# Gated cross-attention and mixture of experts: seven pairs of batches per turn of the attention loop instead of two

## The diff under test

The constant `TURN`, the number of pairs written out per turn, goes from 2 to 7. The loop then makes two turns of seven pairs in place of seven turns of two. The pairs, their steps and their order are the same on every engine, and so is the code ahead of the loop and behind it.

```diff
-TURN = 2
+TURN = 7
```

## The program it belongs to

```python
# x (32, 100, 512), ctx (32, 361, 256); Wq 512x2048, Wk and Wv 256x2048, Wo 2048x512
# 16 heads of 128; 32 experts, 4 picked per token, inner size 256
q = rmsnorm((layernorm(x) @ Wq) in heads, gq);  k = rmsnorm((ctx @ Wk) in heads, gk);  v = ctx @ Wv
attn = softmax(q k^T / sqrt(128))
x = x + tanh(g_xattn) * ((attn v) @ Wo)
# the experts, on the rows of the new x
logits = layernorm(x) @ gate_w.T + gate_b;  top 4, softmax over the four
gate = min(rows @ w_gate[e] + b_gate[e], 7);  up = clip(rows @ w_up[e] + b_up[e], -7, 7)
y = sum over the four of weight * (((up + 1) * gate * sigmoid(1.702 * gate)) @ w_down[e] + b_down[e])
x = x + tanh(g_ffn) * y
```

## Baseline

| | |
|---|---|
| time, median of 3 (lowest to highest) | 3680.46 us (3673.99 to 3681.26) |
| the profiled execution: its time / its span | 3675.85 us / 3674.0 us |
| PE busy | 3412.6 us, 93% of the span |
| DVE, ACT, POOL busy | 1867.8, 1589.0, 1434.2 us |
| mean granted TensorE clock | 0.978 |
| instructions in the span | 65124 |
| transfer queues that carry instructions (q8, q14) | 168 packets, 2.75 MB and 105 packets, 0.85 MB |
| share of PE, and of "issue", in the chain of work that ended last | 83%, 4% |

### Profiler output for the unedited kernel

The page is one execution under the profiler, slowest core; times in us unless marked ns, Lnnn a source line. Parts: engine busy times, 40 slices in busy tenths (PEclk is TensorE's granted clock), DMA queues, the critical chain, the costliest instruction groups (busy, mean ns, idle before and its releaser), DMA issues.

```text
span 3674.0 us, 65124 instructions
## 1 busy us (share of the span) xinstructions
PE 3412.6 (93%) x21016; PEld 2125.1 (58%) x21017; DVE 1867.8 (51%) x3576; ACT 1589.0 (43%) x3366; POOL 1434.2 (39%) x1336
## 2 busy tenths in 40 slices
PE   2699999999999999999999999999379999999998
PEld 1466766666676676666667666676254444444443
DVE  4756565565655656566565555656582222222222
ACT  2455555554555555455555555555102222222222
POOL 1234434343343434334343343433414444444444
PEclk9899999999999999999999999999679999999999
DMA  4010000100010000010000000000125565665441
GB/s 155 14 22 13 18 23 18 22 13 18 14 26 19 17 18 13 18 26 14 22 13 18 23 18 22 13 13 12 28 68 106 126 158 135 172 156 124 75 71 31
DMA packets 115780, 173.26 MB, mean 47 GB/s; under 512 B 18066, under 2 KB 66816, under 8 KB 115508
## 3 DMA queue, kind: packets, MB, share of 16 engines
q0 software_dynamic: 30000, 63.66, 9.3%
q1 hardware_dynamic: 79203, 93.41, 9.1%
q10 hardware_dynamic: 6304, 12.58, 0.9%
HBM read 129.61 MB, written 48.35 MB: 48 GB/s over the span
## 4 chain that ended last, share of the span: by engine, by line
PE 83%; DVE 6%; issue 4%; POOL 2%; DMA 2%; ACT 1%; SPq 0%; DVEq 0%; POOLq 0%; ACTq 0%
PE ps_k L1406 13%; PE ps_s L1601 12%; PE ps_a L1350 11%; PE ps_a L1458 9%; PE ps_w L1436 7%; PE ps_a L1375 7%; PE ps_s L1450 7%; PE ps_a L1549 4%; PE ps_k L1623 3%; PE ps_w L1623 3%; PE ps_a L1502 2%; PE ps_w L1570 2%; POOL rk L677 1%; PE ps_s L1599 1%; ACT kn L892 1%
## 5 line engine op out<-in xcount | busy, mean ns | idle before, releaser
L664 POOL TENSOR_TENSOR probs<-probs,p_inv 100x722 f32<-100x722 f32 x256 | 354.9, 1389 | 764.0 <-DVE p_inv L1101 763.9
L1406 PE MATMUL ps_k<-wk_sb,ctxT 128*128 128x512 f16 x2304 | 587.0, 382 | 0.0
L858 ACT ACTIVATE probs<-ps_s,s_bias,rq 100x361 f32<-100x361 f32 x512 | 333.1, 654 | 397.4 <-DVE s_bias L1094 396.4
L1601 PE MATMUL ps_s<-w_ring,xT_tile 128*128 x1056 | 491.2, 608 | 0.0
L1458 PE MATMUL ps_a<-pT,ctx 128*128 128x400 f16 (+1 forms) x2304 | 412.2, 332 | 38.0 <-DVE ctxT L1020 38.0
L1436 PE MATMUL ps_w<-wo_sb,oT 128*100 128x512 f16 x1536 | 376.9, 382 | 1.2 <-DVE oT L1111 1.2
L1105 DVE SCALAR_TENSOR_TENSOR pT<-ps_a,pT 128x400 f16<-128x400 f32 (+1 forms) x384 | 207.5, 568 | 321.9 <-ACT pT L868 321.9
L755 POOL DMA_INDIRECT out<-o_tile,scatter_now x132 | 211.1, 1599 | 405.0 <-issue 296.2
L1450 PE MATMUL ps_s<-kT,qT 128*100 128x361 f32 x1024 | 357.3, 470 | 3.4 <-ACT probs L858 3.4
L1310 DVE TENSOR_SCALAR g_min<-ps_s 128x256 f32<-128x256 f32 x132 | 56.0, 425 | 591.2 <-PE ps_s L1601 591.2
L674 POOL TENSOR_SCALAR k_se<-k_ss,epsk 128x12 f32<-128x12 f32 x128 | 41.1, 321 | 798.9 <-DVE k_ss L1135 682.4
(11 more groups left out here) (212 smaller groups left out, 5200.4 us busy)
## 6 DMA issues: line engine op xcount, KB each, us to landing
w_ring<-in_L_ffn_w_gate SPq DMA_DIRECT2D x32, 512.0 KB, 4.1
w_ring<-in_L_ffn_w_up SPq DMA_DIRECT2D x32, 512.0 KB, 5.1
w_ring<-in_L_ffn_w_down SPq DMA_DIRECT2D x32, 512.0 KB, 6.0
ctx_whole<-in_ctx SPq DMA_DIRECT2D x32, 256.0 KB, 2.8
x_in<-in_x SPq DMA_DIRECT2D x32, 200.0 KB
x1xn<-in_x SPq DMA_DIRECT2D x32, 200.0 KB
out<-x1xn SPq DMA_DIRECT2D x32, 200.0 KB
xn_rows<-x1xn SPq DMA_DIRECT2D x32, 200.0 KB
```

The lines of the kernel that those rows point to most:

```text
L664: pool.tensor_tensor(pr, pr, p_inv[:, parity, 2 * hp:2 * hp + 2].unsqueeze(2) .broadcast_to([SQ, 2, SK]), ALU.mult).then_inc(probs_ready, 1)
L858: act.activation(probs[:, (l - lag) % 2, h, :], ps_s[0:SQ, j, 0:SK], ACT.Exp, bias=s_bias[:, hp, j:j + 1], scale=rq[:, g, h, r:r + 1], acc ...
L1406: last = mm(ps_k[:, t, :], ctxT16[:, slot, CC * xp + c, 128 * t:128 * t + 128], wk16[:, l % NG, c, W_HALF[wp], :], start=(c == 0 and (xp, ...
L1601: last = mm(ps_gu[:, r, :], xT_tile[:, r, c, :], wr[:, ds(w + c * 2 * F, 2 * F)], start=False, stop=(c == MC - 1))
```

## On the chip

New time over old: 0.9953, so close to no change.

| | before | seven pairs per turn |
|---|---|---|
| time, median (lowest to highest) | 3678.71 us (3673.99 to 3681.26) | 3661.15 us (3657.8 to 3663.66) |
| ratio, with its 95% interval | | 0.9953 [0.9943, 0.9964] |
| profiled execution: its time / its span | 3675.85 / 3674.0 us | 3663.66 / 3661.9 us |
| instructions in the span | 65124 | 65049 |
| instruction packets on q8 | 168 | 157 |

The account below looks back on a forecast made before the run. TensorE was taken to bound the attention, its matmuls busy 150.8 us of each 153.5 us pair. 3680.5 us less 22.5 us for five jumps gives 3658 us; the prediction was 3657 us, range 3649 to 3667.

Parts of the forecast that it names:

- the instruction stream is fetched anew from the top: At the attention loop's jump back: TensorE's six idle pauses, about 3.05 us each, 18.3 us in all, are instruction fetch.
- The clock's part: Attention pairs after some jumps: granted clock 0.50 right after one, that pair taking 159.56 us where another took 157.01.
- The price of 4.5 us per jump: Attention loop: six longer pairs exceed 153.5 us by 27 us in total, 4.5 us each, clock included.
- All engines pause together, and all of the pause is on the path: At the loop's jump: all engines pause together, and PE has nothing to catch up with, so all the pause counts.
- nothing is given back, the experts' part is untouched: Outside the removed jumps: no loss; seams in straight code run in 153.50 and 153.60 us, experts' part untouched.
- 22.5 us: Attention loop: the gain from five of six jumps taken away, between 21 and 24 by which jump stays.
- 3658 us: Whole kernel: the sum 3680.5 us less 22.5 us; the stated prediction was 3657 us.
- The way to a slower kernel: Attention loop: longer body fetched worse, 13 seams at 4.5 us each, giving 3712 us; slower given chance 0.02.

## Afterwards

### Why the prediction was right, and where it was a size off

**The main cause: the jump of the loop stops TensorE, and five of six such stops are gone.** TensorE's stream sets the time of the attention; in a pair of 153.5 us it is busy for 150.8 us. In the kernel before it stood idle for 2.9 to 3.3 us at each jump back, with nothing to wait for, and the pair was 3.2 to 6.1 us longer; over the six jumps that was 27.0 us. With seven pairs per turn one jump is left, at 4.7 us in the profiled execution, and the same 14 pairs take 2153.7 us instead of 2176.0 us. The count of jumps settles it: with 13, 6, 1 and 0 jumps the pairs took 2208.1, 2176.0, 2153.7 and 2147.0 us, and the kernel 3715.8, 3679, 3661 and 3652 us. That TensorE's own jumps count most was shown by giving the engines different loops: with TensorE alone still at two pairs per turn the kernel took 3683.6 us, no faster than before, and with TensorE alone at seven pairs 3668.0 us, 11 us faster.

**What the pause is.** The prediction said that the instruction stream is fetched anew from the top, and the rows bear it out. The queue q8 carries instructions in packets of 16.4 KB (168 packets, 2.75 MB). It had 188, 168, 157 and 149 packets with 13, 6, 1 and 0 jumps, and 157 and 168 where only TensorE's loop was at seven or at two. So q8 follows TensorE's stream, and between the kernels with 13, 6 and 1 jumps every jump adds 2.2 to 2.9 packets though no more work is done (the kernel without a jump also has fewer instructions, so its 149 is no measure of one). The turn's own bookkeeping is no rival for the pause: five jumps fewer save 75 instructions on all engines together. The times of the packets say more. In the profiled executions of all kernels with jumps there are 28 pauses of TensorE at its own jump, of 2.7 to 3.3 us. In every one of them exactly one q8 packet starts, 0.1 to 0.7 us after TensorE fell idle; it takes 0.9 to 1.4 us, and TensorE resumes 1.6 to 1.9 us after its end. In the seven pauses in which TensorE waited for VectorE after a jump of the other engines alone, no q8 packet starts. The Trainium skill, "Runtime: NRT & Kernel Launch", section "Instruction fetch mechanics", says that fetching ahead is purely sequential, in blocks of 16 KiB, and that a branch taken to a target outside the two blocks at hand forces a fetch before the engine can go on. The trace agrees on the size of a block and on a fetch in each pause. What fills the 1.6 to 1.9 us behind the packet is in no row.

**The clock's part.** The prediction put the dearer jumps down to the clock, and that held. Over the same 28 jumps there is no overlap: where the granted clock stayed at 1.00 the pair was 2.9 to 3.5 us longer, about the pause alone, with TensorE busy for 151.0 us; where it fell around the end of the pause, to 0.50 to 0.67 in some stretch of 4 us (0.50 is 1.2 GHz), the pair was 4.3 to 6.1 us longer, and the same matmuls kept TensorE busy for 152.3 to 154.0 us. The pause went with a drop three times of six before, nine of thirteen with one pair per turn, six of six with TensorE alone at two, not at the one jump with TensorE alone at seven, and both times in the two profiled executions of the changed kernel. When it falls and when not stays open. The price of 4.5 us per jump was taken from six jumps of one execution, three of them with a drop. Over the 13 jumps with one pair per turn it came out at 4.5 us again; over the six of TensorE alone, all with a drop, it was 5.4 us.

**All engines pause together, and all of the pause is on the path.** For the change as a whole this held. It hid that the engines' jumps have different prices. With seven pairs in TensorE's stream alone the kernel took 3668.0 us: it gained 11 us, not the 17.6 us of the full change. The pairs show it better: they took 14.0 us less than before, where the full change gave 22.3 us. The others' six jumps made six pairs 1.5 to 1.7 us longer, 9.6 us in all, of which TensorE waited 8.3 us for VectorE, whose evictions of TensorE's results came late after its own jump (TensorE's one jump cost 3.4 us there, with no clock drop, and 4.7 us in the full change). While TensorE itself stands still this is hidden, so the two costs do not add up: the others' jumps taken away alone gained nothing.

**The term that was mis-sized: "nothing is given back, the experts' part is untouched".** In the profiled executions the 14 pairs gave 22.3 us, as forecast (22.5 us), but the parts around them took 10.2 us back: 1.3 us ahead of the pairs, 2.3 us in the drain and the routing, 6.6 us in the experts' part. In a second profiled execution of the changed kernel the pairs gave 21.2 us and the experts' part took 5.2 us. The medians fell by 17.6 us, and by 17.8 us when measured again, so 4.7 us are missing from the 22.3 us. That compares one pair of profiled executions with medians, and part of it may lie in the execution before that happened to be profiled: its experts' part, 931.5 us, is the shortest of all seven. So 3658 us was 3 us too low, and there was some luck in that: the sum started from 3680.5 us, the median of three executions, and from the later median of six, 3678.7 us, it gives 3656.2 us, 4.9 us too low.

The code of the experts' part is the same, yet it took 938.1 and 936.8 us in the two profiled executions after, and 937.4 us with TensorE alone at seven pairs. With two pairs it took 931.5 us, and with one pair, with fourteen pairs everywhere and with TensorE alone at two 934.7, 933.5 and 934.4 us. The waits for gathered rows do not by themselves set the three long ones apart: in sum they are 3.1 to 4.6 us there, and 3.4 to 3.9 us in the last three; only the kernel before had 0.7 us. What sets the long ones apart is that one such wait lasted 2.1 to 2.75 us and the clock fell below 1.00 about its end, near the middle of the part, and that TensorE was busy for 908.7 to 910.1 us. In the four others the longest such wait is 0.4 to 1.7 us, there is no such stretch, and TensorE was busy for 907.0 to 907.6 us. All three executions with seven pairs in TensorE's stream are long and none of the four others is; since fourteen pairs are not long, it isn't the length of the body. Whether it comes from where TensorE's code happens to lie or from chance is open: each kernel has one profiled execution, the change two.

**The way to a slower kernel** was a longer body that is fetched worse. With all 14 pairs in one body the pairs took 153.36 us each (2146.99 us over 14) and the kernel 3652.1 us, so it does not exist here, up to that length.

### What to carry to other kernels

Compare the iterations of a loop with each other: where copies of the same work inside one turn are shorter than the one that holds the jump back, the difference times the jumps that go away is what unrolling gives, and here that sum (22.5 us) was met in the loop (22.3 us). Where single jumps differ as they do here (3.2 to 6.1 us), one profiled execution gives their mean only roughly. Look at the engine that sets the time first; here the others' jumps cost 1.5 to 2.1 us each where TensorE did not jump with them, and nothing that the rows show where it did. A change of one stage can still be paid for in part by a stage whose code is the same, so cut the span at the same instructions in both traces before the median is explained.

### What was not expected of the hardware

The jump of TensorE alone was dearer in its profiled execution than that of all engines together: 4.7 to 6.0 us per pair against 3.2 to 6.1 us (32.1 against 27.0 us over six), since the clock fell at each of the six pauses rather than at three. The times of the two kernels do not tell them apart (ratio 1.0005, from 0.9994 to 1.0015), so this may be chance.

The register arithmetic for values that depend on the turn is nearly free: without it, 5748 instructions fewer, a pair went from 153.50 to 153.36 us.

A jump need not mean a fetch for every engine. The queue q14 carries instructions too and does not follow TensorE's loop: it had 105 packets with two pairs per turn and 109 with seven, 104 and 110 where the engines but TensorE had two or seven, and 21 with one pair per turn, none of them from 366 to 2440 us, where all 13 jumps lie. That fits a body of one pair that is short enough to stay at hand; whose it is, and what its jump cost, is not shown.
